# Second-order linear attention, scores: two heads on the two 64-row tiles of the TensorE array, blocks cut at the halves of the queries

## The edit

The stacks of q and k hold two heads on partitions 0 to 48 and two more on 64 to 112, with the row of ones first in each; they arrive in 12 DMAs in a group in place of 6, of half the size. A score matmul contracts 64 rows' worth of partitions at most, and the matmuls of a pair of heads go to the two row tiles of the array and to the two banks of a slot. A block is now one tile of keys by one half of the queries: two heads of it, or four where it is 256 queries or narrower, 20 blocks in a group, of which 12 hold a diagonal and are masked. A value step of a block without a diagonal waits for the square itself. The order of the blocks, value steps and VectorE jobs is set anew; a value step often stands next to another. GpSimd squares blocks 2 and 7 (1024 elements in a partition each; before 1024 and 640). The division's eps is put into the constant `count`, which takes one `tensor_scalar` out of each division. The ones come from four memsets on GpSimd in place of memsets of zero and DMAs of a row.

```diff
-        ONES_ROW = 3 * FEAT
-        ROWS = ONES_ROW + 1
-        q_rows, k_rows = ([sb(f"{n}_rows{k}", [P, HPG, T], F32R) for k in range(2)] for n in "qk")
+        ROWS = 1 + 3 * FEAT
+        TILE_ROWS = P // 2
+        row_tiles = [slice(n * TILE_ROWS, n * TILE_ROWS + ROWS) for n in range(2)]
+        q_rows, k_rows = ([sb(f"{n}_rows{k}", [P, HPG // 2, T], F32R) for k in range(2)] for n in "qk")
...
-        heads_of = lambda i: 1 if width(i) > BANK else 2 if width(i) > BANK // 2 else 4
-        BLOCKS = [(i, h) for i in range(NT) for h in range(0, HPG, heads_of(i))]
+        ALL, EVEN, ODD = slice(0, HPG), slice(0, HPG, 2), slice(1, HPG, 2)
+        BLOCKS = [(i, a, heads) for i in range(NT) for a in halves_of(i)
+                  for heads in ((ALL,) if width_of(i, a) <= BANK // 2 else (EVEN, ODD))]
...
-        SHARED = (1, 16)
+        SHARED = (2, 7)
+        MASKED = [m for m, (i, a, _) in enumerate(BLOCKS) if a == tile(i) * P // BANK]
...
-        ROW_DMAS, Y_DMAS = 6, 2 * HPG
+        ROW_DMAS, Y_DMAS = 12, 2 * HPG
...
-        PARTS_AT, OUT_AT, TURN_AT = 9, 4, 15
+        PARTS_AT, OUT_AT, TURN_AT = 8, 4, 15
...
+                    for pair in range(2):
+                        here = slice(HPG * FEAT * (gi % 2) + PAIR * pair, HPG * FEAT * (gi % 2) + PAIR * (pair + 1))
+                        low, high = (parts[n, part, here].rearrange("(h f) t -> f h t", f=FEAT) for part in (1, 0))
+                        rows_of = lambda blk, count=1: slice(pair * TILE_ROWS + 1 + FEAT * blk, pair * TILE_ROWS + 1 + FEAT * (blk + count))
+                        for blk in twice:
+                            sp.dma_start(stacked[gi % 2][rows_of(blk), :, :].bitcast(F32), high).then_inc(rows_in[gi % 2], LOADED)
+                        sp.dma_start(stacked[gi % 2][rows_of(once), :, :].bitcast(F32), low).then_inc(rows_in[gi % 2], LOADED)
...
-                for h in range(n_heads):
-                    to = lo_ if n_heads == 1 else h * (T // n_heads)
-                    for a, z in zip(cuts, cuts[1:]):
-                        mm = nc.tensor.matmul(slot[:, to + a - lo_:to + z - lo_],
-                                              k_rows[gi % 2][:, first + h, lo_:lo_ + P],
-                                              q_rows[gi % 2][:, first + h, a:z], start=True, stop=True)
+                for one_of, h in enumerate((0, 1) if heads == ALL else (heads.start,)):
+                    for n, rows in enumerate(row_tiles):
+                        to = n * BANK + one_of * (BANK // 2)
+                        mm = nc.tensor.matmul(slot[:, to:to + queries.stop - queries.start], k_rows[gi % 2][rows, h, keys],
+                                              q_rows[gi % 2][rows, h, queries], start=True, stop=True)
...
-                pe.wait_ge(probs_ready, N_BLOCKS * g + last_block(i) + 1)
+                last = last_block(i, a)
+                if last in MASKED:
+                    pe.wait_ge(probs_ready, masked_to(g, last))
+                else:
+                    pe.wait_ge(squared, own_to(g, last))
+                    if any(BLOCKS[m][:2] == (i, a) for m in SHARED):
+                        pe.wait_ge(shared_squared, shared_to(g, last))
...
             def group(g):
                 at(g, score, 0)
                 at(g, score, 1)
-                at(g - 1, add_step, 5, 1)
                 at(g, score, 2)
                 at(g - 1, add_step, 6, 1)
+                at(g - 1, add_step, 6, 0)
                 at(g, score, 3)
+                at(g - 1, add_step, 7, 1)
                 at(g, score, 4)
-                at(g - 1, add_step, 6, 0)
                 at(g, score, 5)
-                at(g - 1, add_step, 7, 1)
                 at(g, score, 6)
+                at(g, add_step, 0, 0)
+                at(g, add_step, 0, 1)
                 at(g, score, 7)
                 at(g, score, 8)
...
-                nc.vector.tensor_scalar(weight[:, :], tile_n(den), 2 * ATT_EPS, None, ALU.add).then_inc(weight_done, 1)
+                nc.vector.reciprocal(weight[:, :], tile_n(den)).then_inc(weight_done, 1)
...
-            nc.gpsimd.memset(k_rows[0][:, :, :].bitcast(F32), 0.0).then_inc(padded[0], 1)
+            for n, buf in enumerate((q_rows[0], k_rows[0], q_rows[1], k_rows[1])):
+                if n:
+                    pool.wait_ge(ones_set, n)
+                nc.gpsimd.memset(buf[0:TILE_ROWS + 1, :, :].bitcast(F32), 1.0).then_inc(ones_set, 1)
...
-    count[:, HD:2 * HD, :] = P * np.arange(NT)
+    count[:, HD:2 * HD, :] = P * np.arange(NT) + 2 * ATT_EPS
```

More of the change, by code:

```diff
@@ L193, in attention @@
         halves = [slice(n * BANK, (n + 1) * BANK) for n in range(HALVES)]
-        w_in, ones_in, v_in = sem("w_in"), sem("ones_in"), sem("v_in")
+        w_in, v_in = sem("w_in"), sem("v_in")
         x_in = [sem(f"x{b}_in") for b in range(NB)]
-        ones, const, strips_ready = sem("ones"), sem("const"), sem("strips_ready")
+        const, strips_ready = sem("const"), sem("strips_ready")
         projected, hi_done, split, values_out = sem("projected"), sem("hi_done"), sem("split"), sem("values_out")
         parts_out, rows_in = ([sem(f"{n}{k}") for k in range(2)] for n in ("parts_out", "rows_in"))
-        padded = [sem(f"padded{k}") for k in range(2)]
+        ones_set = sem("ones_set")
         x_scanned, before_done = sem("x_scanned"), sem("before_done")
@@ L210, in attention @@
         width = lambda i: T - tile(i) * P
-        heads_of = lambda i: 1 if width(i) > BANK else 2 if width(i) > BANK // 2 else 4
-        BLOCKS = [(i, h) for i in range(NT) for h in range(0, HPG, heads_of(i))]
+        halves_of = lambda i: [a for a in range(HALVES) if tile(i) * P < (a + 1) * BANK]
+        from_of = lambda i, a: max(tile(i) * P, a * BANK)
+        width_of = lambda i, a: (a + 1) * BANK - from_of(i, a)
+        ALL, EVEN, ODD = slice(0, HPG), slice(0, HPG, 2), slice(1, HPG, 2)
+        BLOCKS = [(i, a, heads) for i in range(NT) for a in halves_of(i)
+                  for heads in ((ALL,) if width_of(i, a) <= BANK // 2 else (EVEN, ODD))]
         N_BLOCKS = len(BLOCKS)
         N_GROUPS = NB * GROUPS
-        SHARED = (1, 16)
+        n_heads_of = lambda m: HPG if BLOCKS[m][2] == ALL else HPG // 2
+        SHARED = (2, 7)
         shared_to = lambda g, m: len(SHARED) * g + sum(n <= m for n in SHARED)
         own_to = lambda g, m: (N_BLOCKS - len(SHARED)) * g + m + 1 - sum(n <= m for n in SHARED)
-        halves_of = lambda i: [a for a in range(HALVES) if tile(i) * P < (a + 1) * BANK]
+        MASKED = [m for m, (i, a, _) in enumerate(BLOCKS) if a == tile(i) * P // BANK]
+        masked_to = lambda g, m: len(MASKED) * g + sum(n <= m for n in MASKED)
         IN_HALF = [sum(a in halves_of(i) for i in range(NT)) for a in range(HALVES)]
         steps_to = lambda g, i, a: IN_HALF[a] * g + sum(a in halves_of(n) for n in range(i + 1))
-        last_block = lambda i: max(m for m, (step, _) in enumerate(BLOCKS) if step == i)
-        ROW_DMAS, Y_DMAS = 6, 2 * HPG
+        last_block = lambda i, a: max(m for m, (step, half, _) in enumerate(BLOCKS) if (step, half) == (i, a))
+        ROW_DMAS, Y_DMAS = 12, 2 * HPG
         keep["sums_read"], keep["last_moved"] = sums_read, last_moved
@@ L275, in buffer_free, with scores_of, probs_of @@
                     engine.wait_ge(probs_used[a], steps_to(before_g, before_i, a))
+        def scores_of(g, m):
+            i, a, heads = BLOCKS[m]
+            n_heads = n_heads_of(m)
+            return slot_of("block", N_BLOCKS * g + m)[:, :].rearrange("p (h c) -> p h c", h=n_heads)[:, :, 0:width_of(i, a)]
+        def probs_of(m):
+            i, a, heads = BLOCKS[m]
+            start = from_of(i, a) - tile(i) * P
+            return probs[i % RING][:, heads, start:start + width_of(i, a)]
         def at(g, step, *args):
@@ L299, in _ @@
             sp.dma_start(count[:, :], io["count"]).then_inc(v_in, LOADED)
[L300 to L308, removed]
             def parts_to_dram(n):
@@ L317, in rows @@
                 b, gi = divmod(g, GROUPS)
-                here = slice(HPG * FEAT * (gi % 2), HPG * FEAT * (gi % 2 + 1))
-                for k, (stacked, picks) in enumerate(((q_rows, (0, 0, 1)), (k_rows, (0, 1, 0)))):
+                if g < 2:
+                    sp.wait_ge(ones_set, 2 * (g + 1))
+                PAIR = HPG // 2 * FEAT
+                for k, (stacked, twice, once) in enumerate(((q_rows, (0, 1), 2), (k_rows, (1, 2), 0))):
                     n = N_PARTS * b + 2 * (gi // 2) + k
                     sp.wait_ge(parts_out[n % STAGES], 2 * LOADED * (n // STAGES + 1))
[L322 to L325, removed]
+                    for pair in range(2):
[5 more added lines that the diff above has]
+                        sp.dma_start(stacked[gi % 2][rows_of(once), :, :].bitcast(F32), low).then_inc(rows_in[gi % 2], LOADED)
             for n in (0, 1):
@@ L329, in _ @@
             rows(0)
-            ones_rows(1)
             rows(1)
@@ L388, in score @@
             def score(g, m):
```

(86 more changed lines are left out.)

24 lines of the change are left out of this document (6 added, 18 removed).

## The computation

```python
def taylor_feature_map(x):            # FEATURE_DIM = 16, 16 heads of 8 values, 4 batches of 1024 tokens
    ...
    return jnp.concatenate([ones, x / RRD, diag / (RD * R2), off / RD], axis=-1)
q = taylor_feature_map(q)
k = taylor_feature_map(k)
kv = jnp.cumsum(k[..., None, :] * v[..., :, None], axis=2)
y = jnp.einsum('bhtD,bhtdD->bhtd', q, kv)
z = jnp.cumsum(k, axis=2)
denom = jnp.sum(q * z, axis=-1, keepdims=True) + EPS      # EPS = 1e-12
y = y / denom
return y.transpose(0, 2, 1, 3).reshape(b, t, NUM_HEADS * HEAD_DIM) @ Wo.T
...
x = _layernorm(x + _L0_attn_ref(x, ...)); x = _layernorm(x + _L0_ffn_ref(x, ...))
x = _layernorm(x + _L1_attn_ref(x, ...)); x = _layernorm(x + _L1_ffn_ref(x, ...))
```

## The kernel as it stood

| what | before |
|---|---|
| median of 3 executions (lowest to highest) | 688.09 us (687.83 to 702.79) |
| the profiled execution, span | 687.7 us (cores 678.0 to 687.7) |
| TensorE busy, whole span | 598.9 us (87%) |
| VectorE busy | 521.1 us (76%) |
| ScalarE busy | 449.1 us (65%) |
| GpSimd busy | 230.3 us (33%) |
| granted TensorE clock, mean of the core | 0.953 |

### Profiler output for the unedited kernel

How to read it: one execution, slowest core, us unless ns; L and a number is a source line. 1 busy time by engine, 2 the same in 40 slices (tenths; PEclk the granted TensorE clock), 3 DMA queues, 4 the chain that set the end, 5 groups by cost and what they waited for, 6 DMA issues and landing times. The chain is left out here.

```text
span 687.7 us, 11310 instructions; the slowest of 8 cores (678.0 to 687.7 us)
## 1 busy us (share of the span) xinstructions
PE 598.9 (87%) x3624; PEld 347.5 (51%) x3624; DVE 521.1 (76%) x1308; ACT 449.1 (65%) x783; POOL 230.3 (33%) x253
## 2 busy tenths in 40 slices
PE   4676999999999999999999899984687887887786
PEld 2443444444445444444444444443466676765676
DVE  4423566567887668877678867975699999999897
ACT  1345777787776787758887663422366776776594
POOL 8010111111111111012111110631677776776565
PEclk9878999999999999999999999987599999999899
DMA  6997977788875778776678017000000000000000
GB/s 178 195 147 234 163 98 138 137 139 120 131 140 117 106 135 168 130 96 127 86 112 104 1 22 250 2 1 0 0 1 2 2 0 1 1 1 1 2 0 31
DMA packets 20908, 57.12 MB, mean 83 GB/s; under 512 B 4577, under 2 KB 7266, under 8 KB 20594
## 3 DMA queue, kind: packets, MB, share of 16 engines
q1 hardware_dynamic: 20818, 56.35, 45.0%
q10 hardware_dynamic: 32, 0.07, 0.0%
HBM read 34.83 MB, written 17.30 MB: 76 GB/s over the span
## 5 line engine op out<-in xcount | busy, mean ns | idle before, releaser
L497 ACT ACTIVATE att_probs<-att_slot 128x1024 f32<-128x1024 f32 (+3 forms) x320 | 260.6, 872 | 88.4 <-PE att_slot L402 81.0
L402 PE MATMUL att_slot<-att_q_rows,att_k_rows 128*128 128x512 f32 (+3 forms) x768 | 198.8, 382 | 16.5 <-DMA att_k_rows<-y_strips 10.7
L402 PEld LDWEIGHTS att_slot<-att_q_rows,att_k_rows 128*128 128x128 f32 x768 | 122.5, 193 | 148.1 <-ACT att_probs L497 75.9
L623 DVE SCALAR_TENSOR_TENSOR att_probs<-att_probs,att_causal 128x128 f32<-128x128 f32 (+2 forms) x352 | 130.8, 408 | 46.4 <-ACT att_probs L497 46.1
L429 PE MATMUL att_sums<-att_probs,att_v_strips 128*32 128x512 f32 (+3 forms) x1536 | 161.2, 501 | 0.8 <-issue 0.8
L702 POOL TENSOR_TENSOR att_probs<-att_probs 128x1024 f32<-128x1024 f32 (+1 forms) x32 | 52.1, 1629 | 296.9 <-DVE att_probs L612 296.9
L429 PEld LDWEIGHTS att_sums<-att_probs,att_v_strips 128*32 128x32 f32 x1536 | 31.7, 108 | 50.2 <-issue 42.2
L612 DVE COPY att_probs<-att_slot 128x1024 f32<-128x1024 f32 (+1 forms) x32 | 32.7, 1022 | 26.3 <-PE att_slot L402 26.3
L521 DVE SCALAR_TENSOR_TENSOR att_lo<-att_slot,att_hi 128x1024 fp32r<-128x1024 f32 x16 | 19.6, 1225 | 33.3 <-ACT att_hi L478 33.3
L1255 PE MATMUL mix_ring<-mix_c_xk,mix_from_ck 128*128 128x256 f32 x128 | 33.7, 408 | 12.5 <-DVE mix_c_xk L1545 12.5
L119 POOL TENSOR_TENSOR rec_rstd<-rec_var_eps,rec_neg_half 128x8 f32<-128x8 f32 (+1 forms) x6 | 9.0, 1495 | 86.6 <-DVE rec_var_eps L112 86.6
(11 more groups left out here) (229 smaller groups left out, 1016.1 us busy)
## 6 DMA issues: line engine op xcount, KB each, us to landing
att_q_rows<-parts SPq DMA_DIRECT2D x48, 256.0 KB, 6.2
att_k_rows<-parts SPq DMA_DIRECT2D x48, 256.0 KB, 11.3
parts<-att_hi SPq DMA_DIRECT2D x16, 512.0 KB, 4.2
parts<-att_lo SPq DMA_DIRECT2D x16, 512.0 KB, 5.4
den<-in_xT SPq DMA_DIRECT2D x4, 512.0 KB, 8.9
rec_x_in_tok<-in_x SPq DMA_DIRECT2D x4, 512.0 KB, 6.1
num<-y_strips SPq DMA_DIRECT2D x63, 32.0 KB
den<-y_strips SPq DMA_DIRECT2D x63, 32.0 KB
```

The source lines that it names most:

```text
L402: mm = nc.tensor.matmul(slot[:, to + a - lo_:to + z - lo_], k_rows[gi % 2][:, first + h, lo_:lo_ + P], q_rows[gi % 2][:, first + h, a:z], ...
L497: nc.scalar.activation(probs[i % RING][:, first:first + n_heads, 0:w], source, ACT.Square).then_inc(squared, 1)
L623: nc.vector.scalar_tensor_tensor(diag, diag, 1.0, causal[:, None, :].to_broadcast([P, heads_of(i), P]), ALU.add, ALU.mult).then_inc(probs_ ...
```

## Expected

TensorE was taken to bound the attention, ScalarE level after the change; groups fall from 22.0 to 19.2 us, 2.8 us saved in each of 16, so 688 - 44 = 644 us, put at 646, range 628 to 674.

## Timing with the edit

Change in run time: +2.4%.

| | before | after |
|---|---|---|
| median | 687.96 us | 705.4 us |
| ratio of after to before | | 1.0239, 95% interval 1.0216 to 1.0263 |
| the profiled execution, span | 687.7 us | 704.3 us |
| granted clock, mean of a core | 0.948 to 0.969 | 0.902 to 0.914 |
| VectorE, ScalarE busy, whole span | 521.1, 449.1 us | 478.6, 434.6 us |

The account below looks back on a forecast made before the run.

Parts of the forecast that it names:

- TensorE sets the pace before: Attention stage before the change: scores 10.3, value steps 9.6, projection 1.9, together 21.8 us of a 22.0 us group.
- The score term: TensorE's score matmuls in a group: 10.3 us, at best halved to 5.2, taken as 6.5 with two heads streaming at once.
- ScalarE comes level: ScalarE's work in an attention group: 18 blocks 16.7 us plus high part 1.03, 17.8 us, against TensorE's 18.0.
- Two engines at 18 us, coupled by three slots: TensorE and ScalarE in an attention group will not mesh without gaps, so 19.2 us a group is expected.
- The same 2.8 us saved in each of 16 groups: All attention groups: 2.8 us saved in each of 16, 45 us, a little less in the last batch.
- Start and last division: Outside the attention groups, the kernel's start and the last division were to give 1 or 2 us.
- DMA rises to 0.88: DMA's busy share in the attention stage would rise from 0.77 to about 0.88, still under its limit.
- The strongest way to the other side: Rival: row tiles not streaming together, or ScalarE starved; group near 22 us, time 688; chances 0.14 within 2%, 0.06 slower.
- The other half: Rival's first alternative, in TensorE's score matmuls: the two row tiles do not stream at the same time; time stays at 688.

## Review

### Why the prediction was wrong

The forecast was 646 us, faster; measured were 705.4 us against 687.96, ratio 1.0239 (1.0216 to 1.0263).

**The main cause of the outcome.** The new schedule leaves TensorE idle in places where the old one kept it full, and the clock falls to half behind each, which is paid in two parts. (1) The turn of the layer norm's rows came before VectorE had normalised them: both kernels turn behind block 15, but VectorE's normalisation moved from behind mask 8 to behind mask 14. That cost 3.6 us of waiting in each of the three such groups, with half clock behind it. With the turn moved from block 15 to block 18, and nothing else, the kernel took 683.6 us (ratio to before 0.9927), 22 us less. (2) The value steps stood in pairs in some parts of a group and were missing in others. With only their places spread the kernel took 671.5 us (0.976), 34 us less. With both it took 661.7 us (0.9616). The two overlap (22 and 34 give 44 together). That each wait brings on the half clock may be why; it was not shown.

**What the half clock is worth.** With score matmuls repeated where TensorE sat idle, more work and nothing less, the profiled execution took 690.4 us, the mean clock in 100 to 400 us rose from 0.88 to 0.99, and the eight cores took 680 to 689 us against 692 to 704: about 15 us for the clock, net of the added work. It does not come with the row tiles: with every score matmul written twice the clock was 0.98 too. Whether idle time or the smaller amount of work brings it on was not told apart. The Trainium skill, "TensorE: Matmul & The Clock Gate", section "A second HAM failure mode: psum-queue depth-cycling", tells of a kernel in which short idles between matmul groups while PSUM is cycled make the clock swing between its two levels. By that rule, the trace agrees: 1.35 us of idle time, or three idles of 0.35 to 0.42 us close together, stood ahead of the falls of a plain group (one without work of the layer norm).

Step by step:

- *TensorE sets the pace before, 21.8 us of work in a group of 22.0.* Nothing measured speaks against it: it was busy 294 of 300 us.
- *The score term falls from 10.3 to 6.5 us, TensorE's work to 18.0.* Held. Two blocks of 1024 take 0.73 us, 0.36 ns a query and head against 0.56, which gives 6.6 us. The group of after that ran from 140.09 to 163.74 us held 2.7 us of idle time and lost 3.4 us to the clock (the sum of what each microsecond's clock lacked), which leaves, as an estimate, 17.6 us of work at the full clock.
- *ScalarE comes level, at 17.8 us.* Its instructions measured as forecast (1.03 and 0.60 us).
- *Two engines at 18 us, coupled by three slots, give 19.2 us a group.* **This step failed.** 1.2 us was allowed for gaps; the plain groups with a projection took 21 to 24 us in after, and the one above lost 2.7 us to gaps and 3.4 to the clock. The sum took each engine's work in a whole group as what counts. A block waits for the slot of three blocks earlier, and ScalarE takes 1.03 us for a block, so one engine can run ahead of the other by some 2 us, an estimate, and the work must balance within that and not within 20. TensorE had pairs of steps (1.3, 1.9, 1.7 and 1.5 us at the full clock) and the projection (1.9 us) between blocks, and ScalarE waited for it, 1.96 us behind one pair, 1.12 behind the next and 2.38 behind the third (the first and the last with TensorE at half clock); then came five blocks in a row without a step, and TensorE waited for ScalarE. Spread, the same jobs took 20.6 us. The clock, which was 1.00 in the stretch of the kernel before that the forecast started from, was taken as given.
- *The same 2.8 us saved in each of 16 groups.* **Failed too**, and by more: the groups of the layer norm were not looked at. The 15 intervals between the instants at which VectorE takes a group's sums out show it: the six that the layer norm touches grew from 140.5 to 163.2 us in the profiled core (141.3 to 158.0 as a mean of the cores), the nine others from 193.7 to 197.6 (198.9). The new place of VectorE's normalisation stood in the new kernel's order.
- *Start and last division give 1 or 2 us.* They gave more: 6.3 us at the start and 3.5 behind the attention.
- *DMA rises to 0.88 and stays under its limit.* Its share fell (0.77 to 0.62 in 140 to 180 us), as the groups grew longer. The trace shows no wait of TensorE for it in the attention.
- *The strongest way to the other side, ScalarE starved behind pairs of value steps and the projection, 688 us.* This half of it was the right mechanism, with 0.06 for slower far too little weight, and its time was capped at that of before, since the clock and the late layer norm were left out. The other half, row tiles that do not stream at the same time, did not come.

What stays open: with the steps spread and the turn later a plain group is 20.7 us, not 19.2, and the kernel at 661.7 us, not at the 646 of the forecast. With the steps spread its TensorE work is 18.9 us, 1.3 more than the 17.6 of the order in pairs, and 1.7 us are waits: 0.24 and 0.65 for ScalarE and 0.80 for VectorE's mask. An order without the wait for the mask was not tried. The Trainium skill, "TensorEngine Tiling (Array Packing)", section "PSUM Bottleneck", says that tiling speeds TensorE and not the emptying of PSUM, which may then bound. The trace agrees in part: with the steps spread TensorE waits 0.9 us a group for ScalarE to empty a slot, but ScalarE is busy for 32.1 of 40 us, and not full.

### What to carry to other kernels

When a change makes the full engine's work cheaper, the next limit need not be the next engine's total: here it was how evenly both engines' work lies within the depth of the buffers between them. Write the order out with durations and look at every stretch as long as the slots reach; then look at the rare stages apart (here 3 groups of 16 carried about the whole loss). And once TensorE has idle gaps, its clock is a part of the sum: adding idle-time work there is a cheap probe for it.

### What the runs showed of the hardware

Two fp32r matmuls with 49 rows each on the two 64-row tiles, to two banks, stream at once: four of 512 columns took 0.73 us. Two value steps of 512 queries on 32-column tiles, side by side, overlap a little: the next matmul starts 1.86 us behind the first, and 0.99 us behind a step that stands alone. Breaking up the pairs of steps and of score blocks cost TensorE some 1.3 us a group (17.6 to 18.9 us, the first an estimate), and was still worth 34 us. The clock fell to 1.2 GHz behind a gap of 1.35 us, and behind three of 0.35 to 0.42 us close together, in a group that was otherwise busy. And twice the score matmuls made the kernel only 0.4% slower, while the mean clock in 100 to 400 us rose from 0.88 to 0.98.
